# First attention: six of a half unit's twelve shift-row transfers issued by ScalarE instead of SyncE

**Trace summary.** How to read it: one execution, slowest core, us unless ns; L and a number is a source line. 1 busy time by engine, 2 the same in 40 slices (tenths; PEclk the granted TensorE clock), 3 DMA queues, 4 the chain that set the end, 5 groups by cost and what they waited for, 6 DMA issues and landing times.

```text
span 1232.7 us, 27773 instructions
## 1 busy us (share of the span) xinstructions
PE 1038.4 (84%) x11110; PEld 492.2 (40%) x11110; DVE 1027.8 (83%) x3008; ACT 547.0 (44%) x754; POOL 236.3 (19%) x175
## 2 busy tenths in 40 slices
PE   6898888888887887449987887745899999999998
PEld 3331111111111111333212331323677777777777
DVE  5767888778887883688989988789999999999972
ACT  5516666566665667311034566412343333343331
POOL 7100400000000000200036326000133233233342
PEclk7758999889998898866559988855899999999999
DMA  2311011210000000333000000000000000000000
GB/s 71 45 25 24 12 27 28 34 20 1 2 1 1 1 1 2 137 51 52 0 2 1 2 2 1 2 1 3 2 3 7 6 3 8 5 5 7 5 5 9
DMA packets 15105, 18.95 MB, mean 15 GB/s; under 512 B 7209, under 2 KB 9725, under 8 KB 14720
## 3 DMA queue, kind: packets, MB, share of 16 engines
q1 hardware_dynamic: 14368, 16.12, 7.1%
q0 software_dynamic: 608, 1.06, 0.3%
HBM read 6.37 MB, written 1.05 MB: 6 GB/s over the span
## 4 chain that ended last, share of the span: by engine, by line
DVE 49%; PE 30%; SPq 9%; issue 5%; DMA 3%; ACT 2%; POOL 1%; DVEq 0%; ACTq 0%; POOLq 0%
DVE mhalf L1319 12%; SPq L443 8%; DVE mhalf L1439 5%; PE ps L900 4%; DVE probs L1589 4%; DVE vall L1702 4%; PE ps L1164 3%; DVE splits L1705 3%; PE ps L1153 3%; PE ps L870 3%; DVE probs L1581 2%; PE ps L1141 2%; PE ps L1113 2%; DMA big<-sh 2%; PE ps L890 2%
## 5 line engine op out<-in xcount | busy, mean ns | idle before, releaser
L1319 DVE TENSOR_REDUCE mhalf<-ps 128x1 f32<-128x512 f32 x512 | 316.5, 680 | 76.3 <-PE ps L870 76.2
L667 ACT ACTIVATE probs<-ps 128x1024 f32<-128x1024 f32 x256 | 249.7, 1022 | 136.1 <-PE ps L890 136.1
L870 PE MATMUL ps<-big 48*128 48x512 bf16 x512 | 192.0, 435 | 58.2 <-DMA big<-sh 38.5
L589 POOL TENSOR_TENSOR probs<-dist,big 128x512 f32<-128x512 f32 x92 | 118.1, 1301 | 335.7 <-DVE splits L1705 266.8
L890 PE MATMUL ps<-big 51*128 51x512 bf16 x512 | 154.8, 422 | 6.3 <-DMA big<-sh 4.6
L900 PE MATMUL ps<-probs,big 128*32 128x512 f32 x1024 | 151.3, 666 | 0.4 <-ACT probs L667 0.4
L870 PEld LDWEIGHTS ps<-big 48*128 48x128 bf16 x512 | 41.8, 97 | 273.4 <-DVE mhalf L1319 184.6
L749 ACT ACTIVATE big<-ps 128x512 f32<-128x512 f32 x128 | 69.5, 595 | 175.6 <-PE ps L1141 164.7
L1153 PE MATMUL ps<-xT,big 128*128 128x256 f32 x512 | 138.4, 394 | 1.0 <-DVE probs L1718 1.0
L1164 PE MATMUL ps<-probs,big 128*128 128x256 f32 x512 | 131.8, 381 | 3.4 <-ACT probs L767 3.4
L1141 PE MATMUL ps<-splits,vall 64*128 64x32 bf16 x6144 | 88.2, 175 | 26.7 <-DVE splits L1705 24.4
(11 more groups left out here) (219 smaller groups left out, 1304.7 us busy)
## 6 DMA issues: line engine op xcount, KB each, us to landing
big<-splits SPq DMA_DIRECT2D x64, 48.0 KB
big<-sh SPq DMA_DIRECT2D x192, 1.0 KB
big<-splits SPq DMA_DIRECT2D x80, 32.0 KB, 2.2
big<-L_ffn_w_down_in SPq DMA_DIRECT2D x1, 2048.0 KB, 7.9
big<-L_ffn_w_up_in SPq DMA_DIRECT2D x1, 2048.0 KB, 12.4
big<-splits SPq DMA_DIRECT2D x16, 96.0 KB, 2.8
big<-splits SPq DMA_DIRECT2D x64, 16.0 KB
big<-splits SPq DMA_DIRECT2D x16, 64.0 KB, 2.3
```

What stands on the lines that cost most here:

```text
L589: pool.tensor_tensor(gated[:, q % 2], relued[:, q % 2], ge[:, m % 2, 2 * q:2 * q + 2, :], ALU.mult)\
L667: act.activation(probs[:, V % 2, 2 * pr:2 * pr + 2, :], score_ps[:, E % 2], ACT.Exp, scale=D0 ** -0.5).then_inc(exp_done, 1)
L870: pe.matmul(ring_slot(ring_no["max", k]), QS[HEADS_AT[par], n, qh, x, qt * P:(qt + 1) * P], KS[HEADS_AT[par], n, x, kh * QC:(kh + 1) * QC] ...
L1319: dve.tensor_reduce(mhalf0[:, u % 2, 8 * par + 4 * x + qt, kh:kh + 1], ring_wait(ring_no["max", k]), X, ALU.max)\
```

**Timings so far.**

- median of 3 runs: 1239.31 us
- the profiled execution: 1234.67 us
- its span: 1232.7 us
- TensorE busy: 1038.4 us (84%)
- VectorE busy: 1027.8 us (83%)
- ScalarE busy: 547.0 us (44%)
- mean granted TensorE clock: 0.862
- chain that ended last, SP's queue at L443: 8%
- chain that ended last, landing of `big<-sh`: 2%

**Reference program.**

```python
q = jax.nn.relu(inputs @ wq + bq)
k = jax.nn.relu(inputs @ wk + bk)
v = jax.nn.relu(inputs @ wv + bv)
q = q.reshape(b, s, NUM_HEADS, HEAD_DIM)
k = k.reshape(b, s, NUM_HEADS, HEAD_DIM)
v = v.reshape(b, s, NUM_HEADS, HEAD_DIM)
scores = jnp.einsum('bqhd,bkhd->bhqk', q, k) / np.sqrt(HEAD_DIM).astype(np.float32)
attn = jax.nn.softmax(scores, axis=-1)
out = jnp.einsum('bhqk,bkhd->bqhd', attn, v).reshape(b, s, h)
```

**Modification.** For each half unit SP issues the six transfers with `x` = 0 and ScalarE (`act`) the six with `x` = 1. ScalarE's stand in its stream after the exponential of step 10 of the half unit before; those of the first half unit stand after its reads of V (`take_v(1)`). Each engine waits for the same split (`shift_split`) before it issues.

```diff
@@ SP
                 for i in range(3):
                     for par in range(2):
                         at = 64 * par + SHIFT0 + i
-                        for x in range(2):
+                        for x in range(1):
                             sp.dma_start(QS[at:at + 1, n, qh, x, :].rearrange("o (t n) -> o t n", n=P),
                                          sh[8 * par + 4 * x:8 * par + 4 * x + 4, i, :]).then_inc(shift_rows, 16)
@@ ScalarE
+            def send_shift(u):
+
+                n, qh = divmod(u, 2)
+                act.wait_ge(shift_split, 3 * u + 3)
+                for i in range(3):
+                    for par in range(2):
+                        at = 64 * par + SHIFT0 + i
+                        act.dma_start(QS[at:at + 1, n, qh, 1, :].rearrange("o (t n) -> o t n", n=P),
+                                      sh[8 * par + 4:8 * par + 8, i, :]).then_inc(shift_rows, 16)
+
             def exps(u):
...
                     if e == 1 and u:
                         read_o(u - 1)
+                    if e == MAX_TURN and u + 1 < HALVES:
+                        send_shift(u + 1)
 
             take_v(1)
+            send_shift(0)
             act.wait_ge(split_done, 4)
```

**Predicted.** The prediction took a ring through four engines to bound the first attention, its wait moving from transfers to exponentials. It added 4.5 us over 15 half units and 5.3 us for the first to 1239.3: 1249 us, range 1222 to 1266.

**Effect.** The edit cost 2.4% of the run time.

The changed kernel takes 1269.33 us (median of 4 runs, 1267.79 to 1271.73) against 1240.69 us before: a ratio of 1.0241, 95% interval 1.0205 to 1.0277. It is 28.6 us slower; forecast were 1249 us, 9.7 us slower, with a range that ended at 1266. The traces are of single executions, 1234.67 us before and 1271.73 after, and so lie 37 us apart, more than the medians. From the maxima of the first half unit to those of the last one the trace is 30.9 us longer.

The account below looks back on a forecast made before the run.

Parts of the forecast that it names:

- where the wait goes: First attention's half units: the wait moves from the transfers to the exponentials, TensorE stopping at step 13 until about 213.7.
- 0.3 us lost per half unit: First attention: next half unit starts near 217.8 instead of 217.44, in each of 15 half units, 4.5 us in all.
- the 4.1 us: Estimated time from TensorE's return at step 13 to its last value product's end, against 4.46 us before.
- its sum: Whole kernel: 1239.3 + 4.5 for 15 half units + 5.3 for the first half unit = 1249 us.
- The forecast 0.36 us: Loss per half unit, rounded to 0.3 us in the prediction: next one starts near 217.8 instead of 217.44.
- what earlier rows are worth: First attention: TensorE's idle time near the half unit's end, 15 times 2.8 us, 42 us at most.
- the first half unit: Start of first attention: ScalarE issues after its last read of V; TensorE starts at 93.4 instead of 88.15, 5.3 us.
- The strongest case for faster: ScalarE's stream: a transfer costs far less than 0.6 us, each half unit wins 2 us, 1211 us; faster 0.20.
- the case for over 1290 us: SP's and ScalarE's queues slow each other to 1.2 us per issue, over 1290 us; slower as a whole 0.62.

**Why the prediction had the direction right and the size wrong.**

**The main cause.** ScalarE's six issues stand in the stream of exponentials, and TensorE needs the exponential behind them. They took 4.06 us after VectorE had split the maxima (225.37 to 229.43), so the exponential of step 11 began at 229.53, and TensorE stood idle 3.63 us at step 13, which it had passed without a stop before. This replaces the stop of 2.78 us for the rows at the half unit's end, and more of the work behind it runs at the lower clock: a half unit takes 27.4 us instead of 25.7, with 0.9 us more of idle time and 0.8 us more for the same matmuls. With the six given to GpSimd instead the kernel took 1175.61 us, 62.5 us less than the kernel before that was timed beside it. With the same six on GpSimd and ScalarE's stream merely held for 3.93 us by work that writes a constant, it took 1258.35 us, 19.4 us more than the kernel before beside it, at 27.3 us per half unit. So holding that stream costs 82 us by itself, whoever sends the rows: it undoes the 62.5 us that earlier rows are worth and takes 19 us more. The changed kernel took 11.0 us more than the one with the held stream. By the two traces 6.8 us of that come with the first half unit, where ScalarE's issues let TensorE start 6.4 us later than before the change, 4.2 us in the next three, 2.7 of them a wait of VectorE that is shown at the end, and 0.6 us in all the others.

**Right: where the wait goes.** The prediction said that exponential 11 would start 3.7 us after the split, that TensorE would stop at step 13 until it was done, and that the rows would then be early. On the clock of the changed kernel's trace each of these is there, the first one somewhat later: the split ends at 225.34, exponential 11 starts 4.2 us behind it, at 229.53, TensorE goes on at 230.61, and the last row lands near 231.4, 5 us before it is used.

**Wrong: 0.3 us lost per half unit.** It was 1.7 us, or 24 us in the 14 half units behind the first. The step that failed is the time from TensorE's return at step 13 to the end of its last value product, for which the prediction took 4.1 us. It took 6.1 us (230.61 to 236.72), for the granted clock was at 0.50, the level of 1.2 GHz, in 5.4 us of that: eight matmuls of the value product took 1.94 us instead of 1.07. At the upper level the 4.1 us would have held: with TensorE's wait filled by 15 repeated matmuls, three half units kept the clock at 1.00, and one of them needed 4.07 us for this stretch and 25.2 us in all. The kernel before had a slow stretch in its trace, right behind its own stop (0.50 from 219.1 to 222.5, with a value product of 1.84 us), and the prediction did not put the clock into its sum.

In terms of that sum, from the split to the next half unit's start it took 11.3 us (225.34 to 236.65), where 8.9 were forecast: 2.0 us of the difference are the slow work, and 0.5 us the issues and their wait, 4.2 us to the start of exponential 11 instead of 3.7. Against that, the rest of the half unit, from its start to the next split, fell from 17.3 us to 16.1, because the slow stretch no longer falls there. This gain was not in the sum either. The forecast 0.36 us, the 0.5 us of the issues and the net 0.8 us of the clock make up the 1.7.

The Trainium skill has the slow restart in "TensorE: Matmul & The Clock Gate", section "HAM oscillation — how this bites in real kernels": a loop that waits for data in every round starts each round on the lower clock. The trace of the changed kernel agrees, as TensorE goes on at 0.50 behind its stop; in the kernel before it went on at 1.00, and the clock fell 1.6 us later.

**Wrong: what earlier rows are worth.** The prediction took 42 us as the most that earlier rows could win, 2.8 us of idle time in 15 half units. The kernel with GpSimd's issues won 62.5 us. With GpSimd as the second issuer the half unit fell from 25.7 us to 21.75, 4 us each: 2.7 us were idle time and 1.3 us were the clock, which then stayed at 1.00 throughout. The stop of the kernel before came with two prices, the wait and the slow work behind it, and only the first was counted. That the clock fell because of the stop is not shown: with the wait filled, it fell in most half units all the same.

**About right: the first half unit.** Predicted were 5.3 us for issues that come only after ScalarE's last read of V. TensorE began it 6.4 us later, since the six issues took 5.11 us instead of 3.7. With SP issuing all twelve of the first half unit again, 6.1 us of it came back in the trace, but the medians only went from 1269.33 to 1264.15 us, or by 2.6 us when each is set against its own runs of before; how much of the total this start is stays open within that.

**The rivals.** The strongest case for faster, issues that cost ScalarE almost nothing, did not come: they cost 0.58 to 0.72 us each in the half unit shown. Nor did the two queues slow each other down to 1.2 us per issue, the case for over 1290 us. Yet the price is not proportional: with three issues by ScalarE and nine by SP the kernel took 1220.41 us, 17.7 us less than the kernel before beside it. TensorE then stopped for only 1.45 us, less than the stop for the rows that it replaced.

**What to carry to other kernels.**

A transfer costs its issuer's stream its issue time, and in a stream that feeds a ring of engines that time is worth as much as compute: give small, urgent transfers to an engine whose stream no one waits for. When a wait for data is shortened by putting issues in front of other work, compare the two stops, not the transfers: six issues were too many here, three were a gain, and six on the idle engine were worth 62.5 us. And price a stop of TensorE by what its matmuls take afterwards too (1.94 us against 1.07), as it shows in the trace of the kernel before.

**What the runs showed of the hardware that was not expected.**

**SP's issues slow down while ScalarE issues, not while GpSimd does.** In the kernel before, where SP alone sends the rows, it issued a transfer in 0.573 us (median of 192). With ScalarE issuing the other half SP took 0.638 us and ScalarE 0.707 us (medians of 96; ScalarE without SP was not measured); with GpSimd at the same time SP took 0.573 us again, and GpSimd 0.518 us. The Trainium skill, "DMA: Bandwidth & Descriptors", section "Issuing engines are not separate DMA queues", says that issuing from several engines saves only the time on the sequencer, "which is usually small relative to the DMA itself". The first half agrees: six issues each by SP and GpSimd were done in 3.7 us, where twelve by SP took 7.4. The second does not hold for these transfers of 1 KB: an issue of 0.573 us stands beside 1.60 us from the last issue's end to its landing, and as the landings overlap, the time on the sequencer was most of the delay.

**The clock can fall while TensorE is busy.** With TensorE's wait filled by 15 more matmuls of 48 rows, one half unit had it busy without a gap from 250 to 256 us, and the granted clock still fell from 1.00 to 0.50 at about 252.2; in three other half units of the same kernel it stayed at 1.00. With three issues by ScalarE TensorE stopped for 1.4 us in every half unit looked at, and the clock stayed at 1.00 in some of them (23.2 us long) and fell in others (24.3 and 25.8 us). What decides between them was not tried.

**A cast of 16 partitions that took 2.15 us.** In the third half unit of the changed kernel VectorE's cast of the shift (0.215 us in nearly all the others) took 2.15 us, and the subtraction behind it 1.01 us instead of 0.28:

```profile
139.10 2.13 POOL L551 TENSOR_TENSOR splits<-xT,splits 128x1024 bf16<-128x1024 f32 x1
139.16 2.15 DVE L1354 CAST sh<-shf 16x128 bf16<-16x128 f32 x1
...
141.17 1.03 POOL L545 CAST splits<-tmp 128x1024 bf16<-128x1024 f32 x1
141.34 1.01 DVE L1356 TENSOR_TENSOR sh<-shf,sh 16x128 bf16<-16x128 f32 x1
```

The cast starts 0.06 us after GpSimd's 2.13 us operation and ends 0.08 us after it, and the subtraction ends 0.15 us after GpSimd's cast. The Trainium skill, "SBUF — State Buffer", section "SBUF: two separate sides", tells of a pair of ports that GpSimd and some VectorE instructions (those in a two-port mode, or with two inputs in SBUF against a GpSimd instruction that reads SBUF) lock for a whole instruction, so that the later one waits; the trace agrees. It cost the changed kernel 2.7 us once. In the kernel before, the one overlap was the other way round: VectorE's subtraction began at 131.53 and GpSimd's cast at 131.65, and the subtraction took its usual 0.28 us.
